# A 30-step loop over 16 streams: GpSimd computes a power one stream ahead, VectorE centres two of eight tiles, and TensorE's bias product becomes narrower

## The chip, the core and the metric

The kernel runs on one core of one Trainium2 chip. The metric is the time of one execution in microseconds (us) on the device. The core has TensorE (PE in the profile; PEld is its loading of weights), VectorE (DVE), ScalarE (ACT), GpSimd (POOL) and SyncE (SP), which issues most of the DMAs. Each engine works through its own list of instructions in order; between engines, order is made by semaphores alone.

## The reference, cut to what matters

`x` and `adj` are 128 matrices of 128 x 128. A graph layer, a 30-step loop, a second graph layer and a layer of experts follow each other, each added to its input. The change is in the loop:

```
def step(h, _):
    h = h + 0.01 * jnp.tanh(h)
    h = h * jax.nn.sigmoid(h)
    h = _layernorm(h, ln_w, ln_b)
    h = jnp.einsum('bsc,dc->bsd', h, W) + b
    return (h, None)
x, _ = jax.lax.scan(step, x, None, length=N_ITERS)      # N_ITERS = 30
```

where `_layernorm` takes off the mean over the 128 channels and multiplies with `rsqrt(var + 1e-5)`.

## The kernel before

All data of the loop stay on the chip. The 128 matrices are 16 streams of 8 tiles of 128 x 128 (`STREAMS`, `TILES`); `values[s]` is a stream's state in SBUF, laid 8 x 128 along the free dimension. Every engine runs its own loop of 16 slots per step, 480 slots in all, each engine with another stream in hand. What orders the work around the change are the lags, in slots: Silu 1, statistics 2, scaling 5, transposes 13, copy and product 14 (`SILU_LAG`, `STATS_LAG`, `SCALE_LAG`, `FLIP_LAG`, `EVAC_LAG`). The first step (`peeled`) and the 16 slots behind the last (`tail`) are written out apart.

In one slot:

- **VectorE** takes the statistics of a stream in four instructions of two tiles each (L690, into `pair_stats`, a ring of 4), multiplies tiles 6 and 7 of an earlier stream with their reciprocal deviation (L756, two instructions, after waiting for `it_pow`), makes variance plus epsilon from the statistics (L694, into `it_vars`, which sets `it_var`), and adds 0.01 times the Tanh to the product (L775; in the first step L771, both of whose inputs are in SBUF).
- **GpSimd** waits for `it_var`, raises the variance to the power -1/2 (L573, 8 numbers per partition, into `it_rstd`), waits for that power (`it_pow`), and multiplies tiles 0 to 5 (`POOL_TILES` = 6) with it (L576).
- **TensorE** transposes the eight tiles of a stream into one of four PSUM buffers (`flip`, L1317), once both scalings and L775 of the slot before are done; then it makes the product of the stream before (`rows`): in each of two PSUM banks the bias as one bf16 product over four tiles, 512 columns (L1323, from `bias_mv`, 4 x 128 wide), and on it, tile by tile, the transposed state times `w_ffn` (L1327, two passes per tile).
- **ScalarE** copies the transposed tiles to SBUF (L1151, `turned`), takes Tanh of a product (L1160) and Silu of a state (L1163).

`w_ffn` holds W times `ln_w`, with the mean over the input channels taken off in each output channel. So the product is the same whether the state's mean has been taken off or not, and none of the scalings takes it off. `bias_mv[0]` holds `W ln_b + b` split into three bf16 pieces in three rows, the others zero; a product with ones adds them up.

Of the kernel before, what the change touches and what calls it, by code (L numbers as in the profile page):

```python
# [6 lines left out]
BF16 = mybir.dt.bfloat16  # L7
# [7 lines left out]
P = 128  # L15
# [3 lines left out]
def network(nc, x, adj, W_w, W_b, a_w, a_b, ln_w, ln_b, F_W, F_b, G_w, G_b,  # L19
# [45 lines left out]
    with ExitStack() as ctx:  # L65
# [43 lines left out]
        pair_stats = [sb(f"pair_stats{j}", [P, TILES // 2, 6]) for j in range(4)]  # L109
# [69 lines left out]
        w_ffn = sb("w_ffn", [P, P])  # L179
        w_mix = sb("w_mix", [P, 2, P])  # L180
        h_bias = sb("h_bias", [P, 3, GW], BF16)
        bias_mv = [sb(f"bias_mv{j}", [P, 4, P], BF16) for j in range(2)]
# [341 lines left out]
        def _(pool):  # L524
# [5 lines left out]
            for j in range(2):  # L530
                nc.gpsimd.memset(bias_mv[j][:, :, :], 0.0)
# [38 lines left out]
            def iteration(base):  # L570
                for s in range(STREAMS):
                    pool.wait_ge(it_var, base + (s + 1))
                    nc.gpsimd.tensor_tensor(it_rstd[s % 8][:, :], it_vars[s % 4][:, :], minus_half[:, 0:TILES],  # L573
                                            ALU.pow).then_inc(it_pow, 1)
# [3 lines left out]

            iteration(0)
            with pool.Fori(STREAMS, STEPS, STREAMS) as q:  # L580
                iteration(q)

# [97 lines left out]
        def _(dve):  # L680
# [46 lines left out]
            link(nc.vector.tensor_tensor(crow[:, 1, 0:D], ring[3][:, 0, :], bias_rows[:, 1, 0:D], ALU.add))  # L727
            for piece in range(3):
# [3 lines left out]
            for piece in range(3):  # L732
# [3 lines left out]
                for j in range(2):  # L736
                    last = nc.vector.tensor_copy(bias_mv[j][row, :, :],
                                                 cpart[row, piece, 1 + j, 0:D].unsqueeze(1).to_broadcast([1, 4, P]))
# [8 lines left out]
            def iteration(base, peeled=False, tail=False, slots=range(STREAMS)):  # L747
                for k in slots:
                    (n, s), (m, r) = stages([STATS_LAG, SCALE_LAG], k, base, peeled, tail)
                    if n is not None:  # L750
                        dve.wait_ge(silu_done, n + 1)
                        statistics(pair_stats[s % 4], values[s]).then_inc(it_stats, 1)
                    if m is not None:
                        dve.wait_ge(it_pow, m + 1)
                        for t in range(POOL_TILES, TILES):
                            last = nc.vector.tensor_scalar(values[r][:, t, :], values[r][:, t, :],  # L756
                                                           it_rstd[r % 8][:, t:t + 1], None, ALU.mult)
                        last.then_inc(it_scaled_v, 1)
                    if n is not None:
                        dve.wait_ge(it_stats, n + 1)  # L760
                        variance(it_vars[s % 4][:, :], pair_stats[s % 4]).then_inc(it_var, 1)
# [378 lines left out]
        def _(act):  # L1140
# [5 lines left out]
            def iteration(base, peeled=False, tail=False, slots=range(STREAMS)):  # L1146
                for k in slots:
                    (n, s), (l, v) = stages([EVAC_LAG, SILU_LAG], k, base, peeled, tail)
                    if n is not None:
                        act.wait_ge(it_flip, n + 1)  # L1150
                        nc.scalar.copy(turned[s % 4], ring[s % 4]).then_inc(it_turned, 1)  # L1151
# [149 lines left out]
        def _(pe):  # L1301
# [18 lines left out]
            def rows(dst, terms, bias=None):  # L1320
                for bank in range(2):
                    if bias is not None:
                        nc.tensor.matmul(dst[:, 4 * bank:4 * bank + 4, :], ones_bf[:, :], bias_mv[bias][:, :, :],  # L1323
# [251 lines left out]
```

## Time and profile before

| | us |
|---|---|
| median of 3 runs (2481.98 to 2483.86) | 2482.62 |
| the profiled execution, its own time | 2483.75 |
| its span, first to last instruction | 2481.9 |
| busy in the span: PE | 2369.7 (95%) |
| DVE | 2068.3 (83%) |
| POOL | 2019.6 (81%) |
| ACT | 1883.0 (76%) |

The span runs from the first instruction to the last; the execution's own time is somewhat longer. Busy shares are averages over stages with different limits. In the timelines an instruction stands with its start, its duration, its engine, line and operation, its tiles with partitions and elements, and how many alike follow each other (x2). TensorE's ends are modelled, since its products are pipelined.

### The profile page before, as it was taken

What the parts mean: (1) busy time and instruction counts of PE and PEld (TensorE: products, weight loads), DVE (VectorE), ACT (ScalarE), POOL (GpSimd) and SP (SyncE); (2) the same over time, 40 slices, a digit from 0 to 9 for tenths busy, and PEclk for the clock granted to TensorE, in tenths of its full rate; (3) what the DMA queues carried; (4) which work ended last, traced back from release to release, by engine and by line L of the source; (5) the groups of instructions that cost most, each with busy time, mean ns of one, the idle gap of its engine ahead of it and who ended that gap; (6) DMA issues with size and microseconds to landing.
All of it is one profiled execution on the core that took longest, in us unless ns stands there. A gap on an engine that the chain in (4) does not pass through costs nothing.

```text
span 2481.9 us, 61267 instructions
## 1 busy us (share of the span) xinstructions
PE 2369.7 (95%) x19696; PEld 2308.8 (93%) x19953; DVE 2068.3 (83%) x5803; ACT 1883.0 (76%) x2317; POOL 2019.6 (81%) x1718
## 2 busy tenths in 40 slices
PE   6929999999999999999999999999998999999999
PEld 6819999999999999999999999999988899999999
DVE  6999999999999999999999999996877344444443
ACT  3889999999999999999999999975654333333333
POOL 5869999999999999999999999997667644444444
PEclk9969999999999999999999999999998999999999
DMA  9200000000000000000000000011334555555554
GB/s 251 90 0 1 0 0 0 0 0 0 0 0 0 0 0 0 0 0 0 0 0 0 0 0 0 0 30 38 114 117 147 198 214 211 210 214 212 208 213 151
DMA packets 124232, 162.43 MB, mean 65 GB/s; under 512 B 14638, under 2 KB 77258, under 8 KB 124144
## 3 DMA queue, kind: packets, MB, share of 16 engines
q1 hardware_dynamic: 115056, 144.26, 17.5%
q0 software_dynamic: 9088, 17.14, 2.0%
q8 instruction: 37, 0.61, 0.1%
q14 instruction: 51, 0.42, 0.1%
HBM read 36.35 MB, written 24.58 MB: 25 GB/s over the span
## 4 chain that ended last, share of the span: by engine, by line
DVE 58%; PE 32%; issue 6%; ACT 2%; POOL 1%; DMA 0%; SPq 0%; DVEq 0%; POOLq 0%; ACTq 0%
DVE pair_stats L690 26%; DVE state L775 20%; PE psum L1505 11%; PE psum L1514 11%; DVE state L756 7%; PE psum L1327 4%; PE psum L1317 2%; DVE it_vars L694 2%; PE psum L1478 1%; ACT state L1168 1%; DVE x_stats L690 1%; DVE resid L802 1%; PE psum L1495 1%; DVE state L771 1%; POOL sorted_rows L622 1%
## 5 line engine op out<-in xcount | busy, mean ns | idle before, releaser
L1327 PEld LDWEIGHTS psum<-w_ffn,turned 128*128 128x128 f32 x7680 | 1009.6, 192 | 36.1
L1327 PE MATMUL psum<-w_ffn,turned 128*128 128x128 f32 x7680 | 1013.1, 275 | 12.8 <-issue 0.2
L573 POOL TENSOR_TENSOR it_rstd<-it_vars,minus_half 128x8 f32<-128x8 f32 x480 | 785.7, 1637 | 0.0
L576 POOL TENSOR_TENSOR state<-state,it_rstd 128x768 f32<-128x768 f32 x480 | 708.2, 1475 | 37.6
L690 DVE BATCH_NORM_STATS2 pair_stats<-state 128x6 f32<-128x256 f32 x1920 | 685.3, 418 | 0.0
L1317 PE MATMUL psum<-ident,state 128*128 128x128 f32 x4352 | 594.0, 280 | 54.8 <-DVE state L771 44.4
L775 DVE SCALAR_TENSOR_TENSOR state<-state,psum 128x1024 f32<-128x1024 f32 x464 | 560.6, 1208 | 0.5 <-ACT state L1160 0.3
L1317 PEld LDWEIGHTS psum<-ident,state 128*128 128x128 f32 x4352 | 476.2, 142 | 71.8 <-issue 54.5
L1163 ACT ACTIVATE state<-state 128x1024 f32<-128x1024 f32 x480 | 512.6, 1068 | 29.3 <-DVE state L771 9.1
L1151 ACT COPY turned<-psum 128x1024 f32<-128x1024 f32 x480 | 485.7, 1012 | 56.9 <-PE psum L1317 19.6
L1160 ACT ACTIVATE state<-psum 128x1024 f32<-128x1024 f32 x464 | 481.3, 1037 | 0.0
L1274 ACT ACTIVATE adjT<-psum 128x512 f32<-128x512 f32 x312 | 186.3, 597 | 284.6 <-PE psum L1505 283.2
L1077 DVE TENSOR_TENSOR resid<-psum,adjT 128x128 f32<-128x128 f32 x312 | 90.9, 291 | 293.6 <-PE psum L1514 293.2
L1505 PE MATMUL psum<-resid,adjT 128*128 128x128 f32 x2496 | 332.4, 276 | 0.0
L1514 PE MATMUL psum<-resid,adjT 128*128 x2496 | 331.8, 276 | 0.3 <-issue 0.2
L756 DVE TENSOR_SCALAR state<-state,it_rstd 128x128 f32<-128x128 f32 x960 | 321.0, 374 | 0.0
L1514 PEld LDWEIGHTS psum<-resid,adjT 128*128 128x128 f32 x2496 | 304.4, 192 | 2.2 <-issue 1.4
L1505 PEld LDWEIGHTS psum<-resid,adjT 128*128 128x128 f32 x2496 | 305.6, 193 | 0.9 <-issue 0.7
L1323 PE MATMUL psum<-bias_mv,ones_bf 128*128 128x512 bf16 x736 | 279.2, 379 | 0.0
L622 POOL DMA_INDIRECT sorted_rows<-state,slot x128 | 124.1, 970 | 78.0 <-issue 52.5
L663 POOL DMA_INDIRECT out_dram<-resid,store_at x144 | 148.9, 1034 | 45.0 <-issue 34.3
L653 POOL TENSOR_TENSOR store_at<-adjT,slab_skip 128x1 int32<-128x1 int32 x84 | 16.2, 193 | 133.3 <-DMA adjT<-sorted_rows 118.4
(236 smaller groups left out, 1844.0 us busy)
## 6 DMA issues: line engine op xcount, KB each, us to landing
adjT<-resid SPq DMA_DIRECT2D x312, 320.0 KB
resid<-in_x_dram SPq DMA_DIRECT2D x16, 512.0 KB, 7.2
state<-in_adj_dram SPq DMA_DIRECT2D x16, 512.0 KB, 7.2
adjT<-sorted_rows SPq DMA_DIRECT2D x91, 66.5 KB, 1.9
resid<-sorted_rows SPq DMA_DIRECT2D x65, 66.5 KB, 1.9
resid<-in_L_ffn_W_dram SPq DMA_DIRECT2D x16, 256.0 KB
adjT_dram<-adjT SPq DMA_DIRECT2D x7, 512.0 KB, 4.5
adjT<-adjT_dram SPq DMA_DIRECT2D x7, 512.0 KB, 3.5
```

Of the source, the lines that this page charges most:

```text
L573: nc.gpsimd.tensor_tensor(it_rstd[s % 8][:, :], it_vars[s % 4][:, :], minus_half[:, 0:TILES], ALU.pow).then_inc(it_pow, 1)
L576: nc.gpsimd.tensor_tensor(values[s][:, 0:POOL_TILES, :], values[s][:, 0:POOL_TILES, :], wide(it_rstd[s % 8][:, 0:POOL_TILES]), ALU.mult).t ...
L690: last = nc.vector.bn_stats(dst[:, i, :], src[:, 2 * i:2 * i + 2, :].rearrange("p t d -> p d t"))
L756: last = nc.vector.tensor_scalar(values[r][:, t, :], values[r][:, t, :], it_rstd[r % 8][:, t:t + 1], None, ALU.mult)
L775: nc.vector.scalar_tensor_tensor(values[k], values[k], 0.01, ring[k % 4], ALU.mult, ALU.add).then_inc(state_read, 1)
L1151: nc.scalar.copy(turned[s % 4], ring[s % 4]).then_inc(it_turned, 1)
L1160: nc.scalar.activation(values[k], ring[k % 4], ACT.Tanh).then_inc(tanh_done, 1)
L1163: nc.scalar.activation(values[v], values[v], ACT.Silu).then_inc(silu_done, 1)
L1317: last = nc.tensor.transpose(dst[:, t, :], src[:, t, :], ident[:, :])
L1327: last = nc.tensor.matmul(dst[:, t, :], stationary(t), moving(t), start=bias is None and m == 0, stop=m == len(terms) - 1, skip_group_chec ...
L1505: last = nc.tensor.matmul(psH[o % 4][:, c, :], w1[:, c * P:(c + 1) * P], turned_T[o // 2 % 4], start=True, stop=True)
L1514: last = nc.tensor.matmul(psY[o % 2], hidden[o % 4][:, c, :], w2_all[:, bass.ds(e, 1), c, :].rearrange("p o d -> p (o d)"), start=c == 0, ...
```

## The change

GpSimd: the power of stream s + 1 comes ahead of the scaling of stream s; one power stands ahead of the loop, and the last step is written out, since nothing follows its last scaling. VectorE: L756 takes the mean of the tile from `pair_stats` (a ring of 8 now, as it is read three slots later) off before it multiplies. ScalarE: the copy of the transposed tiles adds 1.0 to each element. TensorE: for tiles 0 to 5 the bias comes as before, over four tiles in the first bank and over two in the second; tiles 6 and 7 are multiplied with `w_ffn_and_bias`, which is `w_ffn` plus the bias divided by 128 in each row. Their state has mean zero and has had 1.0 added, so the bias comes out of the product itself; for tiles 0 to 5 the added 1.0 falls out, as the columns of `w_ffn` add up to zero. `bias_mv` is one tile wide and read four or two times over. One instruction in the preparation makes `w_ffn_and_bias`.

```
-        pair_stats = [sb(f"pair_stats{j}", [P, TILES // 2, 6]) for j in range(4)]
+        pair_stats = [sb(f"pair_stats{j}", [P, TILES // 2, 6]) for j in range(8)]
...
+        w_ffn_and_bias = sb("w_ffn_and_bias", [P, P])
...
-        bias_mv = [sb(f"bias_mv{j}", [P, 4, P], BF16) for j in range(2)]
+        bias_mv = [sb(f"bias_mv{j}", [P, P], BF16) for j in range(2)]
...
-            def iteration(base):
+            def power(base, s):
+                pool.wait_ge(it_var, base + (s + 1))
+                nc.gpsimd.tensor_tensor(it_rstd[s % 8][:, :], it_vars[s % 4][:, :], minus_half[:, 0:TILES],
+                                        ALU.pow).then_inc(it_pow, 1)
+
+            def iteration(base, end=False):
                 for s in range(STREAMS):
-                    pool.wait_ge(it_var, base + (s + 1))
-                    nc.gpsimd.tensor_tensor(it_rstd[s % 8][:, :], it_vars[s % 4][:, :], minus_half[:, 0:TILES],
-                                            ALU.pow).then_inc(it_pow, 1)
+                    if not end or s + 1 < STREAMS:
+                        power(base, s + 1)
                     pool.wait_ge(it_pow, base + (s + 1))
                     nc.gpsimd.tensor_tensor(values[s][:, 0:POOL_TILES, :], values[s][:, 0:POOL_TILES, :],
                                             wide(it_rstd[s % 8][:, 0:POOL_TILES]), ALU.mult).then_inc(it_scaled, 1)
 
+            power(0, 0)
             iteration(0)
-            with pool.Fori(STREAMS, STEPS, STREAMS) as q:
+            with pool.Fori(STREAMS, STEPS - STREAMS, STREAMS) as q:
                 iteration(q)
+            iteration(STEPS - STREAMS, end=True)
...
+            link(nc.vector.scalar_tensor_tensor(w_ffn_and_bias[:, :], crow[:, 1, 0:D], 1.0 / D, w_ffn[:, :], ALU.mult,
+                                                ALU.add))
...
                 for j in range(2):
-                    last = nc.vector.tensor_copy(bias_mv[j][row, :, :],
-                                                 cpart[row, piece, 1 + j, 0:D].unsqueeze(1).to_broadcast([1, 4, P]))
+                    last = nc.vector.tensor_copy(bias_mv[j][row, :], cpart[row, piece, 1 + j, 0:D])
...
-                        statistics(pair_stats[s % 4], values[s]).then_inc(it_stats, 1)
+                        statistics(pair_stats[s % 8], values[s]).then_inc(it_stats, 1)
                     if m is not None:
                         dve.wait_ge(it_pow, m + 1)
                         for t in range(POOL_TILES, TILES):
-                            last = nc.vector.tensor_scalar(values[r][:, t, :], values[r][:, t, :],
-                                                           it_rstd[r % 8][:, t:t + 1], None, ALU.mult)
+                            mean = pair_stats[r % 8][:, t // 2, 3 * (t % 2) + 1:3 * (t % 2) + 2]
+                            last = nc.vector.tensor_scalar(values[r][:, t, :], values[r][:, t, :], mean,
+                                                           it_rstd[r % 8][:, t:t + 1], ALU.subtract, ALU.mult)
...
-                        nc.scalar.copy(turned[s % 4], ring[s % 4]).then_inc(it_turned, 1)
+                        nc.scalar.activation(turned[s % 4], ring[s % 4], ACT.Copy, bias=1.0).then_inc(it_turned, 1)
...
                         pe.wait_ge(it_turned, m + 1)
-                        rows(ring[r % 4], [(lambda t: turned[r % 4][:, t, :], lambda t: w_ffn[:, :])], bias=0
-                             ).then_inc(product, 1)
+                        for bank in range(2):
+                            biased = range(4 * bank, min(4 * bank + 4, POOL_TILES))
+                            nc.tensor.matmul(ring[r % 4][:, biased[0]:biased[-1] + 1, :], ones_bf[:, :],
+                                             bias_mv[0][:, :].unsqueeze(1).to_broadcast([P, len(biased), P]),
+                                             start=True, stop=False, skip_group_check=True)
+                            for t in biased:
+                                nc.tensor.matmul(ring[r % 4][:, t, :], turned[r % 4][:, t, :], w_ffn[:, :],
+                                                 start=False, stop=True, skip_group_check=True)
+                        for t in range(POOL_TILES, TILES):
+                            last = nc.tensor.matmul(ring[r % 4][:, t, :], turned[r % 4][:, t, :], w_ffn_and_bias[:, :],
+                                                    start=True, stop=True, skip_group_check=True)
+                        last.then_inc(product, 1)
```

The product of the second graph layer, which also uses `rows` with a bias, reads the narrower `bias_mv[1]` four times over.

## Rows read from the trace of the kernel before

**Rows 1.** Stretches: length, busy us (instructions) of PE, PEld, DVE, ACT, POOL; clock; DMA.

```profile
191.00:1647.00 1456.00, 1443.83 (x11825) 1408.41 (x12056) 1455.84 (x3705) 1392.53 (x1391) 1419.74 (x927) 1.00 0.00 0
1647.00:1700.00 53.00, 47.93 (x387) 46.71 (x394) 47.23 (x102) 20.19 (x33) 51.91 (x75) 0.97 0.25 38
```

**Rows 2.** Chain of waits between 1000 and 1060 us, its shares by line.

```profile
by line: DVE pair_stats L690 43.5%; DVE state L775 35.9%; DVE state L756 11.5%; issue 8.5%; DVE it_vars L694 2.4%; DVEq L827 0.2%; DVEq L754 0.1%
```

**Rows 3.** Timeline of GpSimd in the loop: start us, duration us, what.

```profile
1000.37 1.47 POOL L576 TENSOR_TENSOR state<-state,it_rstd 128x768 f32<-128x768 f32 x1
1001.80 1.64 POOL L573 TENSOR_TENSOR it_rstd<-it_vars,minus_half 128x8 f32<-128x8 f32 x1
1003.52 1.47 POOL L576 TENSOR_TENSOR state<-state,it_rstd 128x768 f32<-128x768 f32 x1
```

**Rows 4.** One line's instructions: count, ns min/median/max, first and last start.

```profile
L573 POOL TENSOR_TENSOR it_rstd<-it_vars,minus_half x480: 1631/1637/1736, 151.8 to 1659.2; 128x8 f32<-128x8 f32 x160
...
L576 POOL TENSOR_TENSOR state<-state,it_rstd x480: 1470/1474/1992, 153.5 to 1660.9; 128x768 f32<-128x768 f32 x160
```

**Rows 5.** Timeline of VectorE in the same slots.

```profile
1001.46 0.66 DVE L756 TENSOR_SCALAR state<-state,it_rstd 128x128 f32<-128x128 f32 x2
1002.04 0.16 DVE L694 TENSOR_SCALAR it_vars<-pair_stats 128x8 f32<-128x8 f32 x1
1002.12 1.21 DVE L775 SCALAR_TENSOR_TENSOR state<-state,psum 128x1024 f32<-128x1024 f32 x1
1003.25 1.43 DVE L690 BATCH_NORM_STATS2 pair_stats<-state 128x6 f32<-128x256 f32 x4
1004.60 0.67 DVE L756 TENSOR_SCALAR state<-state,it_rstd 128x128 f32<-128x128 f32 x2
```

**Rows 6.** Timeline of VectorE while the loop fills: pairs of L756.

```profile
161.85 0.47 DVE L756 TENSOR_SCALAR state<-state,it_rstd 128x128 f32<-128x128 f32 x2
...
196.55 0.48 DVE L756 TENSOR_SCALAR state<-state,it_rstd 128x128 f32<-128x128 f32 x2
...
199.63 0.47 DVE L756 TENSOR_SCALAR state<-state,it_rstd 128x128 f32<-128x128 f32 x2
```

**Rows 7.** Timeline of TensorE while the loop fills: two slots' transposes.

```profile
197.19 1.04 PE L1317 MATMUL psum<-ident,state 128*128 128x128 f32 x8
...
200.28 1.04 PE L1317 MATMUL psum<-ident,state 128*128 128x128 f32 x8
```

**Rows 8.** Timeline of ScalarE while the loop fills; in brackets idle time and its end.

```profile
189.01 1.01 ACT L1151 COPY turned<-psum 128x1024 f32<-128x1024 f32 x1 [1.59 <-PE psum L1317]
189.91 1.04 ACT L1160 ACTIVATE state<-psum 128x1024 f32<-128x1024 f32 x1
190.83 1.07 ACT L1163 ACTIVATE state<-state 128x1024 f32<-128x1024 f32 x1
192.09 1.01 ACT L1151 COPY turned<-psum 128x1024 f32<-128x1024 f32 x1 [0.19 <-PE psum L1317]
```

**Rows 9.** Timeline of GpSimd behind the loop.

```profile
1666.36 0.20 POOL L616 COPY state<-ids 128x8 int32<-128x8 int32 x1
1666.51 1.89 POOL L617 TENSOR_TENSOR state<-resid,x_rstd 128x1024 f32<-128x1024 f32 x1
```

**Rows 10.** One line of VectorE in the experts' stage, columns as in rows 4.

```profile
L1070 DVE TENSOR_SCALAR resid<-adjT,row_scales x91: 334/342/409, 1877.0 to 2442.1; 128x128 f32<-128x128 f32 x91
```

**Rows 11.** Timeline of GpSimd while the loop fills: powers beside the pairs of rows 6.

```profile
161.88 1.73 POOL L573 TENSOR_TENSOR it_rstd<-it_vars,minus_half 128x8 f32<-128x8 f32 x1
...
199.70 1.70 POOL L573 TENSOR_TENSOR it_rstd<-it_vars,minus_half 128x8 f32<-128x8 f32 x1
```

**Rows 12.** Groups by shape, TensorE: count, busy us, mean ns of one, idle before.

```profile
L1323 PE MATMUL psum<-bias_mv,ones_bf 128*128 128x512 bf16 x736 | 279.2, 379 | 0.0
...
L1353 PE MATMUL psum<-h_bias,ones_bf 128*128 128x260 bf16 x16 | 4.5, 283 | 0.0
```

**Rows 13.** One line of VectorE, columns as in rows 4.

```profile
L775 DVE SCALAR_TENSOR_TENSOR state<-state,psum x464: 1203/1208/1223, 191.0 to 1646.9; 128x1024 f32<-128x1024 f32 x155
```

More of the change, by code:

```diff
@@ L530, in _ @@
             for j in range(2):
-                nc.gpsimd.memset(bias_mv[j][:, :, :], 0.0)
+                nc.gpsimd.memset(bias_mv[j][:, :], 0.0)
             nc.gpsimd.memset(mean_mat, 1.0 / D)
@@ L760, in iteration @@
                         dve.wait_ge(it_stats, n + 1)
-                        variance(it_vars[s % 4][:, :], pair_stats[s % 4]).then_inc(it_var, 1)
+                        variance(it_vars[s % 4][:, :], pair_stats[s % 8]).then_inc(it_var, 1)
                     if tail:
@@ L1322, in rows @@
                     if bias is not None:
-                        nc.tensor.matmul(dst[:, 4 * bank:4 * bank + 4, :], ones_bf[:, :], bias_mv[bias][:, :, :],
+                        nc.tensor.matmul(dst[:, 4 * bank:4 * bank + 4, :], ones_bf[:, :],
+                                         bias_mv[bias][:, :].unsqueeze(1).to_broadcast([P, 4, P]),
                                          start=True, stop=False, skip_group_check=True)
```

## The prediction

> **What bounds the kernel now.** I read four views: the stretches (which engines are full in which stage), the timelines of GpSimd and VectorE over two slots of the 30-step loop, the same timelines where the loop fills, and the rows that price single instructions. A slot is the work for one stream in one step; there are 480.
>
> The stretches [rows 1] put 1456 of 2482 us into the loop, and there PE, DVE and POOL all stand at 97% or more. Such shares do not tell which engine sets the pace. The chain of waits inside the loop [rows 2] names VectorE alone, but 8.5% of it is "issue": time in which VectorE waited for nothing that the profile shows. So VectorE is not simply full.
>
> GpSimd's timeline [rows 3] answers it. The power starts at 1001.80 and lasts 1.64, to 1003.44; the scaling starts at 1003.52, 0.08 later, since it waits for that power. The scaling of the slot before ended at 1001.84, and the power, whose variance is long there, started 0.04 before that end. So GpSimd is never out of work: 1.64 + 0.08 + 1.47 - 0.04 = 3.15. From the first scaling at 153.5 to the last at 1660.9 are 479 slots [rows 4], 3.147 each: no slot is lost anywhere. GpSimd sets the loop's pace.
>
> VectorE keeps that pace through a stall. Its two scalings (L756) start at 1001.46, take 0.66 together, and the variance behind them starts 0.58 after them [rows 5]. The pair at 196.55 takes only 0.48 [rows 6]. The missing 0.18 ends where GpSimd's scaling ends: 1001.84 in rows 3, against a pair that runs from 1001.46 to 2.12. The waiting pair is released by GpSimd's scaling, slot after slot, though no semaphore joins the two. So VectorE's own slot is 3.147 - 0.19 = 2.95 (2.94 to 2.97).
>
> **PE and ACT.** While the loop fills, TensorE runs without waits: its transposes start at 197.19 and 200.28 [rows 7], so its own slot is 3.09. That is only 0.06 under the pace. ScalarE's copy, Tanh, Silu and the next copy start at 189.01, 189.91, 190.83 and 192.09, 0.19 of it waited [rows 8]: 2.89.
>
> **GpSimd's power a stream ahead.** Nothing is removed from GpSimd; the scaling now waits for a power that finished one instruction earlier. What does a hand-over without a pending wait cost? In the stage after the loop a copy ends at 1666.56 and the scaling behind it, which waits for nothing, starts at 1666.51 [rows 9]; the scaling-to-power hand-over of rows 3 is also -0.04. The trace has no power with a free scaling behind it, so the bounds are -0.05 and 0.00; I take -0.04. GpSimd's slot becomes 1.64 + 1.47 - 0.08 = 3.03 (to 3.07). The power now needs its variance a slot sooner. With VectorE's scaling of stream s released at the end of GpSimd's scaling of s, the power that follows is that of s + 2, whose variance VectorE made a slot before, about 2.7 us earlier. So the new wait is covered as long as VectorE does not fall behind by a slot. Behind it now stands the scaling of s + 1, which TensorE wants only some eight slots later (the lags of 5 and 13 slots in the code).
>
> **Two tiles centred on VectorE.** L756 gets a second per-partition operand and a second operation. The same form on the same 128x128 tile exists in the expert stage: L1070 has a median of 342 ns [rows 10]. One L756 without stall is about 280 ns: the pair of 0.48 with its second instruction starting 0.20 in [rows 6]. So each costs 0.06 more and the slot 0.12 more. The bounds are nothing (only a longer pipeline, hidden by the next start) and 0.14; I take 0.12, since L1070 is the same form. VectorE's own slot becomes 2.95 + 0.12 = 3.07. That is now above GpSimd's 3.03: VectorE becomes the bound, and its 0.19 stall vanishes as GpSimd is no longer late.
>
> The Trainium skill, VectorE: DVE Perf Modes, section The TRN2 errata, prices a VectorE instruction by elements and mode alone (58 + FD/Accel cycles from SBUF). By it the second operand is free and rival A below results; rows 10 against rows 6 speak for a price.
>
> **The port.** With GpSimd faster than VectorE by 0.04 a slot, will they collide? Near the start there are slots in which the pair was early enough to be running when a power started: the pair of 161.85 against the power of 161.88, which took 1.73, and the pair of 199.63 against the power of 199.70, which took 1.70 [rows 6, 11], against 1.64 elsewhere. So an instruction of the pair holds GpSimd back by up to 0.10, without itself getting longer (0.47 for these pairs). That is more than the 0.04 per slot by which GpSimd gains. GpSimd therefore comes up against the pair's tail and is held to VectorE's pace; VectorE does not pay.
>
> **The narrower bias product.** The second bank's product covers 256 columns where it covered 512. A 260-column one takes 283 ns in the first layer, a 512-column one 379 [rows 12], so TensorE saves 0.10: 3.09 - 0.10 = 2.99. This gains nothing by itself; without it TensorE would hold the loop at 3.09. The two tiles' other weights are a different operand of the same shape: no cost. The broadcast read of the bias row keeps the column count: no cost, covered by 0.08 of slack if it has one.
>
> **The copy with a bias** turns from a copy (1.01) into an activation from PSUM (1.04) [rows 8]: 2.89 + 0.03 = 2.92, under 3.07. Without that cover it would cost 0.03 x 463 = 14 us.
>
> **Once only.** One more instruction in the weights' chain and six narrower copies lie under the loads of the first stage. Two powers now precede the first scaling (+1.6), but the old first scaling stretched by 0.5, and behind it the loop waits for TensorE to fill anyway (0.2 left). After the last full slot five pairs remain: +0.6.
>
> **Sum.** L775 runs 464 times from 191.0 to 1646.9 [rows 13], 3.1445 per slot. At 3.07, 463 slots save 463 x 0.0745 = 34.5; less 0.8 once, 33.7. The profiled execution took 2483.75 (span 2481.9), 1.1 above the median of the runs: 2483.75 - 33.7 = 2450.0, and 2449 beside the median of 2482.62.
>
> **The rivals.**
> A. The second operand is free. VectorE's slot stays 2.95, GpSimd binds at 3.03 and VectorE keeps a stall: 463 x 0.1145 = 53 saved, 2430. For it: only start-to-start time counts, and that of L1070 is not in a row. Against it: 342 against 280. Chance 0.15.
>
> B. Slower: the port turns into a loop. If a hiccup of VectorE by more than the 0.1 for which a pair holds GpSimd lets GpSimd's scaling start ahead of the second half of a pair, VectorE stalls for a whole scaling (about 1.4). Then it has lost its slot of lead, and GpSimd's power waits for the variance that comes after the pair: hand-over 0.08, power 1.60 to the next scaling's start, scaling 1.47, then the second L756 0.26 and the variance 0.16 make 3.57 a slot, and each slot's pair again comes in the middle of a scaling. It decides from the first such slot on: with 420 slots left, 420 x 0.425 = 178 lost, 2660; with 200 left, 2568 against 2483 less what was gained before. For it: the stall of rows 5, and that the loop's filling delays VectorE once. Against it: the drift of 0.04 is smaller than the 0.1. Chance 0.10.
>
> The Trainium skill, SBUF — State Buffer, section Who interferes with whom, speaks for B: the pair of ports that VectorE and GpSimd share is held for a whole instruction, and who starts first blocks the other. The stall of rows 5 agrees; no row here shows a stall of a pair as long as those of B.
>
> C. It does not do what it says: the 0.08 behind a power is the engine's own and not the wait's. GpSimd stays at 3.147: 2482, and VectorE's 0.12 eats the stall. Against it: rows 9. Chance 0.08.
>
> **How the numbers follow.** The forecast (VectorE binds at 3.05 to 3.12, 2440 to 2472) has 0.67: its upper part is for pairs and GpSimd getting in each other's way by some hundredths, and for 0.14 in place of 0.12. The range of 2428 to 2470 takes in A and leaves out B, C and a little. 0.2% is 5 us, about what a measurement of this kernel can tell from no change. Faster by more: forecast and A, 0.82. Within: C, 0.07. Slower: B and what I overlook, 0.11.
>
> **What would show it.** Right: the two scalings at about 340 ns each with hardly a stall, VectorE's slot 3.07 with no "issue" piece; GpSimd's scaling starting at the power's end or before, and some 0.04 of GpSimd lost per slot beside a pair; L1323 half with 256 columns; TensorE's transposes waiting for L775's successor a little longer. Wrong: pairs still stretched by 0.1 or more (A), a power waiting for its variance and pairs near 1 us (B), 0.08 still behind the power (C), or TensorE or ScalarE without idle time in the loop.

## The result and the profile after

| | before | after |
|---|---|---|
| executions, us | 2481.26 to 2483.86, median 2482.3 | 2445.05, 2670.93, 2442.69, 2618.03 |
| the profiled one: its time, its span | 2483.75, 2481.9 | 2445.05, 2443.3 |
| ratio, 95% interval | | 0.9846 [0.9825, 0.9867] |

Two of the four executions of the changed kernel are 7% and 9% longer than the other two; this ratio and those below leave such executions out, and what they are is the main question of the experiments. The kernel before does not scatter like this: of its 35 executions, timed beside the kernels here, 34 took 2479.76 to 2485.39; one took 8685.87, and no trace of that one was kept.

The profiled execution is one of the short ones. Its loop, in the columns of [rows 1], and the shares of its chain of waits between 1000 and 1060 us, to set beside [rows 2]:

```profile
189.70:1605.00 1415.30, 1415.30 (x12063) 1373.55 (x12061) 1415.30 (x3708) 1374.29 (x1391) 1415.30 (x927) 1.00 0.00 0
by line: DVE pair_stats L697 45.1%; DVE state L784 35.6%; DVE state L765 14.0%; issue 3.9%; DVE it_vars L701 3.0%; DVEq L836 0.1%; DVEq L762 0.1%
```

Three engines now stand at 100%, and again the shares decide nothing. TensorE among them, without idle time (1415.30 of 1415.30), is something that the prediction had named as a sign of being wrong; the run without the mean, below, answers it. "Issue" has gone from 8.5 to 3.9%: more than half of VectorE's waiting without a visible releaser is gone. Single lines (count, ns min/median/max, first and last start), beside [rows 4] and [rows 13]:

```profile
L573 POOL TENSOR_TENSOR it_rstd<-it_vars,minus_half x480: 1632/1654/2402, 150.5 to 1612.8; 128x8 f32<-128x8 f32 x160
L581 POOL TENSOR_TENSOR state<-state,it_rstd x480: 1464/1470/1607, 154.4 to 1615.9; 128x768 f32<-128x768 f32 x160
L784 DVE SCALAR_TENSOR_TENSOR state<-state,psum x464: 1200/1219/1253, 189.7 to 1603.8; 128x1024 f32<-128x1024 f32 x155
```

L784 (L775 before) now takes (1603.8 - 189.7) / 463 = 3.054 per slot, where it took 3.1445: 41.8 us less. Ahead of its first start 1.3 are saved. Behind its last, the span goes on for 2443.3 - 1603.8 = 839.5 instead of 835.0: 4.5 are given back. Together 38.6, the difference of the spans.

Timelines of GpSimd and VectorE in the loop, beside [rows 3] and [rows 5]:

```profile
1000.39 1.47 POOL L581 TENSOR_TENSOR state<-state,it_rstd 128x768 f32<-128x768 f32 x1
1001.82 1.65 POOL L573 TENSOR_TENSOR it_rstd<-it_vars,minus_half 128x8 f32<-128x8 f32 x1
1003.44 1.47 POOL L581 TENSOR_TENSOR state<-state,it_rstd 128x768 f32<-128x768 f32 x1
...
1001.62 0.62 DVE L765 TENSOR_SCALAR state<-state,pair_stats,it_rstd 128x128 f32<-128x128 f32 x2
1002.12 0.20 DVE L701 TENSOR_SCALAR it_vars<-pair_stats 128x8 f32<-128x8 f32 x1
1002.20 1.25 DVE L784 SCALAR_TENSOR_TENSOR state<-state,psum 128x1024 f32<-128x1024 f32 x1
```

The scaling starts 0.03 before the power's end (1001.82 + 1.65 = 1003.47), no longer 0.08 behind it. The pair starts at 1001.62, 0.20 ahead of the power and 0.24 ahead of the scaling's end (1001.86), and is not stalled: the variance follows 0.50 after it, against 0.58 in [rows 5]. (By the records it runs beside the end of a scaling for 0.24 without loss; no run shows why.) The power has a median of 1654 ns against 1637: a pair that runs holds it back, by about 0.02 per slot.

TensorE's bias product by shape, and ScalarE's copy in the loop, beside [rows 12] and [rows 8]:

```profile
L1398 PE MATMUL psum<-bias_mv,ones_bf 128*128 128x512 bf16 x480 | 182.3, 380 | 0.0
L1398 PE MATMUL psum<-bias_mv,ones_bf 128*128 128x256 bf16 x480 | 131.0, 273 | 0.0
...
1001.57 1.02 ACT L1160 ACTIVATE turned<-psum 128x1024 f32<-128x1024 f32 x1
1002.49 1.03 ACT L1169 ACTIVATE state<-psum 128x1024 f32<-128x1024 f32 x1
```

Behind the loop, two instructions of VectorE stand still beside GpSimd's last scalings:

```profile
1611.30 1.45 DVE L701 TENSOR_SCALAR it_vars<-pair_stats 128x8 f32<-128x8 f32 x1
...
1615.25 2.62 DVE L765 TENSOR_SCALAR state<-state,pair_stats,it_rstd 128x128 f32<-128x128 f32 x2
```

An eight-column variance that takes 0.17 elsewhere takes 1.45, a pair 2.62 instead of 0.59: 3.3 us together, which would account for most of the 4.5. Such blocked instructions decide this change.

### The profile page after: what moved, and what is told of

Its sections match the earlier page's. It is cut to its first block, busy times and chain, and to the rows that moved or that the text cites. A ratio compares the mean times of both kernels' runs of the same rounds, so it can differ in the third digit from the quotient of the medians.

```text
span 2443.3 us, 61534 instructions
## 1 busy us (share of the span) xinstructions
PE 2342.5 (96%) x19952; PEld 2274.4 (93%) x19953; DVE 2032.7 (83%) x5804; ACT 1865.4 (76%) x2317; POOL 2012.7 (82%) x1718
## 4 chain that ended last, share of the span: by engine, by line
DVE 62%; PE 30%; issue 4%; ACT 2%; POOL 1%; DMA 0%; SPq 0%; DVEq 0%; POOLq 0%
DVE pair_stats L697 27%; DVE state L784 20%; PE psum L1534 11%; PE psum L1525 11%; DVE state L765 8%; PE psum L1337 3%; DVE it_vars L701 2%; PE psum L1326 2%; DVE x_stats L697 1%; ACT state L1177 1%; PE psum L1498 1%; DVE resid L773 1%; DVE state L780 1%; PE psum L1515 1%; DVE resid L811 1%
## 5 line engine op out<-in xcount | busy, mean ns | idle before, releaser
L573 POOL TENSOR_TENSOR it_rstd<-it_vars,minus_half 128x8 f32<-128x8 f32 x480 | 794.8, 1656 | 0.1
L1402 PEld LDWEIGHTS psum<-w_ffn,turned 128*128 128x128 f32 x5760 | 758.1, 192 | 23.6
L1402 PE MATMUL psum<-w_ffn,turned 128*128 128x128 f32 x5760 | 774.6, 275 | 0.0
L784 DVE SCALAR_TENSOR_TENSOR state<-state,psum 128x1024 f32<-128x1024 f32 x464 | 566.3, 1220 | 0.0
L1160 ACT ACTIVATE turned<-psum 128x1024 f32<-128x1024 f32 x480 | 491.7, 1024 | 48.9 <-PE psum L1326 8.4
L1169 ACT ACTIVATE state<-psum 128x1024 f32<-128x1024 f32 x464 | 475.1, 1024 | 0.0
L1398 PE MATMUL psum<-bias_mv,ones_bf 128*128 128x512 bf16 x960 | 313.2, 326 | 0.0
L1405 PE MATMUL psum<-w_ffn_and_bias,turned 128*128 128x128 f32 x1920 | 293.1, 275 | 0.0
L765 DVE TENSOR_SCALAR state<-state,pair_stats,it_rstd 128x128 f32<-128x128 f32 x960 | 288.8, 347 | 0.0
L1405 PEld LDWEIGHTS psum<-w_ffn_and_bias,turned 128*128 128x128 f32 x1920 | 253.3, 192 | 0.0
```

The lines of the kernel that those rows point to most:

```text
L784: nc.vector.scalar_tensor_tensor(values[k], values[k], 0.01, ring[k % 4], ALU.mult, ALU.add).then_inc(state_read, 1)
L1160: nc.scalar.activation(turned[s % 4], ring[s % 4], ACT.Copy, bias=1.0).then_inc(it_turned, 1)
L1402: nc.tensor.matmul(ring[r % 4][:, t, :], turned[r % 4][:, t, :], w_ffn[:, :], start=False, stop=True, skip_group_check=True)
L1405: last = nc.tensor.matmul(ring[r % 4][:, t, :], turned[r % 4][:, t, :], w_ffn_and_bias[:, :], start=True, stop=True, skip_group_check=True)
```

## The experiments

In every kernel lines move by a few; the instructions are named by what they do.

**Part by part.** The power moved alone, everything else as before the change:

> The kernel before with GpSimd's power a stream ahead and nothing else. Theory (GpSimd set the pace, its own slot falls to 3.03, TensorE's 3.087 is next): 463 slots times (3.1445 - 3.087) saved, about 2456, TensorE without idle time, VectorE waiting for Tanh, and no scatter, since VectorE's own slot of 2.95 is below GpSimd's. Rival (TensorE is not next): GpSimd's 3.03, 2429. Rival C of the prediction (0.08 stays behind the power): 2482.

```
+                    if not end or s + 1 < STREAMS:
+                        power(base, s + 1)
```

Measured 2469.49 (2467.89 to 2472.79), ratio 0.9946 [0.9929, 0.9962]. Once steady, the loop is as expected, 3.087 per slot, with TensorE alone in its chain. But the first full slot starts at 203.5 instead of 191.0, so 12.5 us of the gain are lost before the loop is full. In this kernel the pair has one per-partition operand and is not stretched:

```profile
1003.91 0.46 DVE L762 TENSOR_SCALAR state<-state,it_rstd 128x128 f32<-128x128 f32 x2
1004.29 0.16 DVE L700 TENSOR_SCALAR it_vars<-pair_stats 128x8 f32<-128x8 f32 x1
```

From the pair to the variance are 0.38, against 0.50 with two operands: the second operand costs 0.12 per slot.

The other two parts without GpSimd's:

> The changed kernel without GpSimd's part: the power directly ahead of its own scaling as before, the two tiles centred and the bias narrower as changed. The text had GpSimd setting the pace at 3.147, with VectorE stalled 0.19 per slot. Theory: GpSimd still sets it, VectorE's extra 0.10 comes out of its stall: 3.145 per slot and 2482, no gain at all from these two parts alone. Rival (a longer pair, still behind the end of the scaling, delays the variance and the power behind it): 3.145 + 0.1 = 3.25 per slot, 2530.

```
-                    if not end or s + 1 < STREAMS:
-                        power(base, s + 1)
+                    pool.wait_ge(it_var, base + (s + 1))
+                    nc.gpsimd.tensor_tensor(it_rstd[s % 8][:, :], it_vars[s % 4][:, :], minus_half[:, 0:TILES],
+                                            ALU.pow).then_inc(it_pow, 1)
```

2482.47 (2480.79 to 2486.35), ratio 1.0004 [0.9995, 1.0014], 3.1445 per slot; none of ten executions is long. The pair still ends with the scaling, with its variance 0.59 behind it (0.58 in [rows 5]):

```profile
1001.78 1.48 POOL L577 TENSOR_TENSOR state<-state,it_rstd 128x768 f32<-128x768 f32 x1
...
1002.92 0.67 DVE L759 TENSOR_SCALAR state<-state,pair_stats,it_rstd 128x128 f32<-128x128 f32 x2
1003.51 0.16 DVE L695 TENSOR_SCALAR it_vars<-pair_stats 128x8 f32<-128x8 f32 x1
```

So where GpSimd sets the pace, the 0.12 comes out of VectorE's stall and costs nothing.

The second operand taken away (the mean of tiles 6 and 7 isn't taken off):

> The changed kernel without taking the mean off in L765's successor (so tiles 6 and 7 lack the centring, and their bias is a little off): one per-partition operand instead of two. Theory (the second operand costs 0.05 to 0.06 each and makes VectorE the bound at 3.05): VectorE's own slot falls to 2.95, GpSimd binds at 3.03, about 2430, pairs stalled as in the kernel before, and no scatter, since VectorE is again the faster of the two. Rival (the second operand is free and something else binds at 3.05): 2444 as before.

```
-                            last = nc.vector.tensor_scalar(values[r][:, t, :], values[r][:, t, :], mean,
-                                                           it_rstd[r % 8][:, t:t + 1], ALU.subtract, ALU.mult)
+                            last = nc.vector.tensor_scalar(values[r][:, t, :], values[r][:, t, :],
+                                                           it_rstd[r % 8][:, t:t + 1], None, ALU.mult)
```

2445.57 (2445.07 to 2446.39), ratio 0.9851 [0.9834, 0.9867]. The loop runs at 3.032, GpSimd's own pace, 10 us shorter than in the changed kernel. So VectorE's second operand sets the 3.054, and TensorE, whose work is the same in both, does not. The time is 15 above the 2430 expected, mostly because the first full slot starts at 202.4, 12.7 us late like that of the power alone.

**A hiccup that is forced.** Rival B at its strongest: two extra statistics (2.7 us) in VectorE's last slot of the first step.

> The changed kernel with two extra statistics of a stream (8 instructions, about 2.7 us, into tiles that nobody reads) on VectorE, once, in the last slot of the first step. Theory (rival B of the prediction: once VectorE has lost its slot of lead, each power waits for the variance behind a pair of scalings that GpSimd's own scaling has just blocked): 3.57 us a slot instead of 3.05 from there on, 460 slots, so 2444 + 240 = about 2680 in every execution, pairs of L765's successor near 1 us each, powers with idle time ahead of them. Rival (the long executions of the changed kernel have another cause than the port): 2444 + 3 = 2447.

```
+                        if peeled and k == STREAMS - 1:
+                            for j in range(2):
+                                statistics(spare_stats[j], values[s])
```

2685.37 (2682.94 to 2685.49), ratio 1.0814 [1.0796, 1.0832]; 3.571 per slot from the first full one to the last. GpSimd and VectorE in the loop (in brackets idle time and its end):

```profile
1001.66 1.48 POOL L582 TENSOR_TENSOR state<-state,it_rstd 128x768 f32<-128x768 f32 x1
1003.63 1.64 POOL L574 TENSOR_TENSOR it_rstd<-it_vars,minus_half 128x8 f32<-128x8 f32 x1 [0.50 <-DVE it_vars L702]
...
1002.38 1.10 DVE L769 TENSOR_SCALAR state<-state,pair_stats,it_rstd 128x128 f32<-128x128 f32 x2
1003.40 0.16 DVE L702 TENSOR_SCALAR it_vars<-pair_stats 128x8 f32<-128x8 f32 x1
```

The pair starts 0.72 after a scaling; its second half stands until the scaling ends at 1003.14; the variance comes behind it, and GpSimd's power waits 0.50 for that variance. Then the scaling follows the power, and the next pair again comes in its middle. One hiccup of 2.7 us costs 240.

**An attempt to open the loop** by making the variance ahead of the pair:

> The changed kernel with the variance of the slot before made ahead of the pair of scalings, not behind it. Theory (the loop of B closes only because the variance stands behind the blocked pair): about 2444 in every execution, 3.05 a slot, no execution above 2455. Rival (the long executions come from elsewhere): some executions above 2600 as with the changed kernel. A third: VectorE now runs differently against GpSimd, and the price of the order itself shows as some us.

```
+                    if u is not None:
+                        dve.wait_ge(it_stats, u + 1)
+                        variance(it_vars[v % 4][:, :], pair_stats[v % 8]).then_inc(it_var, 1)
...
-                    if n is not None:
-                        dve.wait_ge(it_stats, n + 1)
-                        variance(it_vars[s % 4][:, :], pair_stats[s % 8]).then_inc(it_var, 1)
```

2515.08 (2512.14 to 2519.79), ratio 1.0127 [1.0111, 1.0144]; the theory's 2444 failed. 3.21 per slot, all along:

```profile
1002.15 1.47 POOL L581 TENSOR_TENSOR state<-state,it_rstd 128x768 f32<-128x768 f32 x1
1003.73 1.67 POOL L573 TENSOR_TENSOR it_rstd<-it_vars,minus_half 128x8 f32<-128x8 f32 x1
...
1003.35 0.30 DVE L701 TENSOR_SCALAR it_vars<-pair_stats 128x8 f32<-128x8 f32 x1
```

Now the variance itself, 128x8 elements, stands until the scaling ends (1003.62), and the power follows it. So a scaling blocks not the pair alone but the variance as well: both kinds of TENSOR_SCALAR that VectorE has in the loop.

**The changed kernel again**, unaltered:

> The changed kernel itself, unaltered, five more times. Theory (two steady modes of the loop, and the start decides which): every execution has either 3.054 us per slot and a time near 2444, or falls at some point into the loop of power, scaling, second half of a pair and variance, 3.571 per slot, and then lies between 2445 and 2684, by the number of slots that are left (2444 + 0.517 per slot); nothing lies outside. Rival (the long executions are something outside of this kernel, a disturbance of the chip): their times scatter anywhere, and a trace of one shows the same order of work with all instructions longer.

2448.92, 2445.12, 2443.33, 2443.52, 2669.24 and 2593.31; ratio of the first four 0.9844 [0.983, 0.9858]. None is outside the bounds, and with the four of above 4 of 10 are long. Neither trace of this kernel is of a long one. The next run has one.

**The bias product wide again**, and, unforced, the long execution:

> The changed kernel with the bias product over all eight tiles again, 2 x 512 columns, tiles 6 and 7 on the old weights. The text said that the narrower product gains nothing by itself but that TensorE would hold the loop at 3.09 without it. Theory: 3.087 per slot, as where only the power was moved, 463 x 0.033 = 15 more, 2459; with the start lost as in that run (12 us) 2471. Rival (TensorE has slack that its transposes' starts do not show, the narrowing is worth nothing): 3.054 per slot and 2444.

```
-                        for bank in range(2):
-                            biased = range(4 * bank, min(4 * bank + 4, POOL_TILES))
...
-                        last.then_inc(product, 1)
+                        rows(ring[r % 4], [(lambda t: turned[r % 4][:, t, :], lambda t: w_ffn[:, :])], bias=0
+                             ).then_inc(product, 1)
```

2680.72, 2673.42, 2674.83 and 2457.76. The last is the theory's 2459 and, one execution, prices the narrowing at 13 us; the first, profiled, shows how the steady order is lost. VectorE, then GpSimd, from the last slot of the first step:

```profile
190.94 0.61 DVE L765 TENSOR_SCALAR state<-state,pair_stats,it_rstd 128x128 f32<-128x128 f32 x2
...
191.91 1.22 DVE L784 SCALAR_TENSOR_TENSOR state<-state,psum 128x1024 f32<-128x1024 f32 x1 [0.28 <-ACT state L1169]
...
194.40 0.59 DVE L765 TENSOR_SCALAR state<-state,pair_stats,it_rstd 128x128 f32<-128x128 f32 x2
...
234.52 0.59 DVE L765 TENSOR_SCALAR state<-state,pair_stats,it_rstd 128x128 f32<-128x128 f32 x2
235.03 1.65 DVE L701 TENSOR_SCALAR it_vars<-pair_stats 128x8 f32<-128x8 f32 x1
...
239.07 1.10 DVE L765 TENSOR_SCALAR state<-state,pair_stats,it_rstd 128x128 f32<-128x128 f32 x2
```

```profile
191.12 1.67 POOL L573 TENSOR_TENSOR it_rstd<-it_vars,minus_half 128x8 f32<-128x8 f32 x1
...
194.19 1.63 POOL L573 TENSOR_TENSOR it_rstd<-it_vars,minus_half 128x8 f32<-128x8 f32 x1
...
233.57 1.63 POOL L573 TENSOR_TENSOR it_rstd<-it_vars,minus_half 128x8 f32<-128x8 f32 x1
235.17 1.47 POOL L581 TENSOR_TENSOR state<-state,it_rstd 128x768 f32<-128x768 f32 x1
...
240.32 1.64 POOL L573 TENSOR_TENSOR it_rstd<-it_vars,minus_half 128x8 f32<-128x8 f32 x1 [0.49 <-DVE it_vars L701]
```

Read it in four steps. At 190.94 the pair starts 0.18 ahead of the power, which takes 1.67: GpSimd is held. At 191.91 the first product comes late and VectorE loses time: 0.28 by the row's bracket, about 0.4 from pair to pair (3.46 to 194.40, where a slot takes 3.06 to 3.09). Now the power (194.19) starts ahead of the pair, takes 1.63, and nothing holds GpSimd. It goes at its own pace, (233.57 - 194.19) / 13 = 3.03, against VectorE's (234.52 - 194.40) / 13 = 3.086, and gains 0.057 a slot. After 13 slots the scaling of 235.17 catches the variance of 235.03, which stands for 1.65; VectorE's lead is gone, the next pair takes 1.10, and from there on it is the loop of the forced hiccup.

What made the first product late in this trace can be read from the stretches. Of the changed kernel's short execution, then of this one (columns as in [rows 1]; the clock is the one ahead of the last two numbers):

```profile
183.00:185.00 2.00, 2.00 (x11) 1.85 (x10) 2.00 (x6) 1.88 (x3) 2.00 (x3) 0.52 0.00 0
185.00:187.00 2.00, 2.00 (x20) 1.99 (x20) 2.00 (x8) 1.83 (x2) 2.00 (x2) 1.00 0.03 8
```

```profile
185.00:187.00 2.00, 2.00 (x11) 1.84 (x10) 2.00 (x6) 1.89 (x3) 2.00 (x3) 0.50 0.00 0
187.00:189.00 2.00, 2.00 (x15) 1.90 (x15) 2.00 (x7) 1.64 (x2) 2.00 (x2) 0.77 0.00 0
```

TensorE stood idle for 43 us in the one and 44 in the other before the first transposes of the loop, and begins them at half its clock (1.2 GHz). In the short execution the full 2.4 GHz is granted at about 185, in the long one at about 188. The long one's loop began 1.8 later (first transposes at 180.69, against 178.87), so the clock comes some 1.2 later in the order of work. More of the first product is made at the low clock, the transposes behind it end late, and with them ScalarE's copy and Tanh, for which the first L784 waits: Tanh ends 11.19 behind the first transposes (191.88), against 10.52 in the short one (189.39), whose addition starts 10.84 behind them (189.71) without a wait. About 0.1 of this is the wider product itself.

Could the narrow product come as late? In one trace of it below (the small hiccup with the wait) the clock is 0.50 until 186, with the first transposes at 178.78, and Tanh ends 11.09 behind them (189.87), 0.25 more than those 10.84. In the changed kernel that would use up the pair's lead of 0.20. That it did so in the long executions no trace shows.

An estimate for the changed kernel's own rates: GpSimd gains 3.054 - 3.03 = 0.024 to 0.027 a slot. From 0.18 behind the scaling's end, where the pair was at 194.40, to 0.91, where the variance was caught, are 0.73, or about 28 slots: some 440 of the 480 would be left, and 2444 + 440 x 0.517 = 2671. Three long executions of it or of its nearest variant (below) took 2669.24, 2670.93 and 2670.33. The other two, 2618.03 and 2593.31, would fit an order lost later, with 337 and 289 slots left; what set them off was not seen.

**A small hiccup**, one statistics instruction instead of eight:

> The changed kernel with one extra statistics instruction (0.35 us) in VectorE's last slot of the first step, into a spare tile. Theory (the trace of the run with the wide bias, at this kernel's rates): in the steady loop the pair starts 0.21 before the end of GpSimd's scaling and 0.16 before the power, and holds the power back; 0.34 late, it starts 0.13 behind the scaling's end and holds nothing. GpSimd then goes at its own 3.027 against VectorE's 3.054 and gains 0.027 a slot, until the pair starts 0.9 behind the scaling's end and the next scaling catches the variance behind it: 0.77 / 0.027 = 28 slots of 3.054, then 3.571. With some 440 slots left: 2444 + 440 x 0.517 = 2672 (2665 to 2680) in every execution. Rival 1 (a small delay is made good, only a large one closes the loop): 2444 in about half of the executions, as without it. Rival 2 (the delay closes the loop at once, as the large one did): 2684, 3.571 from the first slot on.

```
+                            nc.vector.bn_stats(spare_stats[0][:, 0, :],
+                                               values[s][:, 0:2, :].rearrange("p t d -> p d t"))
```

2447.08, 2441.63, 2444.93 and 2670.33; ratio of the first three 0.9847 [0.9825, 0.9868]. The theory's "every execution" failed; it is as without the hiccup. The trace of a short one shows why:

```profile
186.30 1.64 POOL L574 TENSOR_TENSOR it_rstd<-it_vars,minus_half 128x8 f32<-128x8 f32 x1
187.90 1.70 POOL L582 TENSOR_TENSOR state<-state,it_rstd 128x768 f32<-128x768 f32 x1
189.56 1.79 POOL L574 TENSOR_TENSOR it_rstd<-it_vars,minus_half 128x8 f32<-128x8 f32 x1
...
186.46 0.60 DVE L769 TENSOR_SCALAR state<-state,pair_stats,it_rstd 128x128 f32<-128x128 f32 x2
...
187.04 1.23 DVE L784 SCALAR_TENSOR_TENSOR state<-turned,state 128x1024 f32<-128x1024 f32 x1
```

The hold is lost as intended: the power of 186.30 starts ahead of the pair of 186.46. But in the first step the addition (here L784, L780 in the changed kernel) has both inputs in SBUF, runs from 187.04 to about 188.3, and holds the scaling up (1.70); the power behind it is held by the next pair (1.79), and the order is back. The addition of the later steps has one input in PSUM and holds nothing. So the delay was put where it is made good; the same delay within the loop was not tried.

**The scaling waits for VectorE's pair** of the stream before, which in the steady order is long done:

> The changed kernel, and GpSimd's scaling of a stream waits until VectorE's pair of the stream before is done. In the steady loop that pair ends some 1.2 us before the scaling starts, so the wait is free there: 3.054 per slot. Theory (the long executions come from a scaling that starts ahead of the second half of a pair): no pair can meet a scaling any more, so the slow loop cannot close, every execution is near 2444 (2440 to 2450), none above 2460. Rival (something else makes the executions long): long ones remain, about one in two. Second rival (the wait itself costs a hand-over of 0.08 on GpSimd): 3.027 + 0.08 = 3.11 per slot, 2470 in every execution.

```
+                    if s > 0 or not (isinstance(base, int) and base == 0):
+                        pool.wait_ge(it_scaled_v, base + s)
                     pool.wait_ge(it_pow, base + (s + 1))
```

2443.06 (2440.13 to 2446.86, five executions), ratio 0.984 [0.9827, 0.9853], 3.054 per slot; none long. With the large hiccup:

> As the run before, with the two extra statistics at the end of the first step that held VectorE up by 2.7 us and made the changed kernel take 2685. Theory: GpSimd waits once for the late pair, VectorE stays ahead in the order, and only the delay itself remains: 2444 + 2.7 = 2447, 3.054 per slot. Rival (a hiccup leads to the slow loop whichever way the scaling waits): 3.571 per slot and 2685.

2442.77 (2442.33 to 2443.89, four), ratio 0.9839 [0.9824, 0.9853], 3.054 per slot: 243 us less than the same hiccup without the wait. Behind the hiccup the trace shows the wait at work once, as GpSimd idles 1.53 until VectorE's pair is done:

```profile
189.88 2.47 POOL L584 TENSOR_TENSOR state<-state,it_rstd 128x768 f32<-128x768 f32 x1 [1.53 <-DVE state L771]
```

With the small one:

> The same small delay, and GpSimd's scaling waits until VectorE's pair of the stream before is done. Theory: GpSimd gains on VectorE for some 15 slots, then its scaling waits for the pair in each slot and can go no further; or the hold is found again at once: 3.054 per slot either way and 2444 in every execution. Rival (a scaling right behind the pair blocks the variance that follows the pair, 1.4 each slot): between 3.2 and 3.6 per slot, 2510 or more.

2442.94 (2442.41 to 2447.70, four), ratio 0.9844 [0.9827, 0.9862]. Its trace makes the delay good through the first step's addition, as that without the wait did (scaling 1.70, power 1.80), so this run says nothing of the wait. In all, none of 13 is long, where without the wait 5 of 14 were; if the wait did nothing, all five would fall on that side with a chance of 2.5%. That the wait undoes a large hiccup is shown. How it acts on the slow drift is not: at 234.52 the pair was done some 0.06 before the scaling of 235.17 started, so a wait for that pair would barely have been felt there. A wait for the variance would be the stricter one; it wasn't tried.

**The same wait with the power moved alone**, for the late start:

> The power a stream ahead alone (2469 with a first full slot 12.5 us late), and GpSimd's scaling waits until VectorE's pair of the stream before is done. Theory (the late start came from scalings in the first step that blocked VectorE's variance, since GpSimd had run past the pair): the order of the first step is kept, the first full slot starts at 191 again, 3.087 per slot behind it: 2457. Rival (the late start has another cause): 2469 as before.

2466.92 (2466.55 to 2468.96), ratio 0.9941 [0.9923, 0.9959]; the first full slot still starts at 202.5. The theory failed. In the first step:

```profile
158.73 0.46 DVE L764 TENSOR_SCALAR state<-state,it_rstd 128x128 f32<-128x128 f32 x2
159.11 1.44 DVE L702 TENSOR_SCALAR it_vars<-pair_stats 128x8 f32<-128x8 f32 x1
160.46 1.21 DVE L779 SCALAR_TENSOR_TENSOR state<-turned,state 128x1024 f32<-128x1024 f32 x1
...
158.94 1.59 POOL L582 TENSOR_TENSOR state<-state,it_rstd 128x768 f32<-128x768 f32 x1
160.48 2.76 POOL L572 TENSOR_TENSOR it_rstd<-it_vars,minus_half 128x8 f32<-128x8 f32 x1
```

The scaling starts beside its own pair (1.59: held a little) and catches the variance (1.44); the addition that follows, started 0.02 before the power, then blocks the power (2.76). Each blocks the other in turn, 4.2 per slot, until the addition with one input in PSUM takes over. The pair was not what met the scaling, so a wait for it can't help. Why the changed kernel's loop isn't late shows where its first scaling meets the first pair:

```profile
154.16 1.76 DVE L765 TENSOR_SCALAR state<-state,pair_stats,it_rstd 128x128 f32<-128x128 f32 x2
...
154.38 1.47 POOL L581 TENSOR_TENSOR state<-state,it_rstd 128x768 f32<-128x768 f32 x1
```

The scaling comes 0.22 behind the pair's start, much as above (0.21). But the second half of a pair with two operands starts 0.25 behind the first (half of 0.50), with one operand 0.19 (half of 0.38). So here it is that half that stands, once (1.76), and not the variance; two slots later the order is the steady one.

## Why the prediction was right, and where it was not

- **GpSimd sets the pace before; its stall on VectorE.** Right: the power alone moved takes the loop from 3.145 to TensorE's 3.087, and centring and narrowing without it change nothing.
- **The hand-over and GpSimd's 3.03.** Right: -0.03 behind the power for the -0.04 taken; 3.03 wherever GpSimd ran free (13 slots of the wide-bias run, and 3.032 with the mean left out). Rival C is gone.
- **The second operand.** Right: 0.12 taken, 0.50 - 0.38 = 0.12 measured. Rival A falls with it. By the Trainium skill, VectorE: DVE Perf Modes, The TRN2 errata, one instruction takes 58 + FD/Accel cycles at 0.96 GHz (its elements over the factor of its mode); with 128 elements that is, as an estimate, 0.19 at a factor of 1 and 0.13 at 2. The one-operand pair's 0.38 for two agrees with the first; the two-operand pair's 0.50 agrees with neither.
- **VectorE's slot.** The sum's main term, 463 x 0.0745 = 34.5, was mis-sized: the slot is 3.054, not 3.07, and the loop gained 41.8. The text read the stall from durations, 0.66 against 0.48, and took 0.19. From start to start, the variance follows a stalled pair after 0.59 (the mean of 159 slots between 400 and 900 us) and a free one after 0.38: the stall was 0.21, and VectorE's slot without it 2.93, just under the 2.94 to 2.97 given. 2.93 + 0.12 is the 3.05 found.
- **TensorE and ScalarE.** Right: the narrow product saves 0.107 (380 - 273 ns, 0.10 taken) and without it TensorE holds 3.087. One sign given for "wrong" came up all the same, TensorE without idle time in the loop; it told nothing, as the same work of TensorE passes at 3.032 (the ends of its products are modelled). ScalarE's copy takes 1.02 (1.04 taken) and stays under the pace.
- **Once only.** Mis-sized: 0.8 us of loss taken, 3.2 found, 1.3 won ahead of the loop and 4.5 lost behind it, where a variance and a pair are caught by GpSimd's last scalings. The two mis-sizes, 7.3 and 2.4 against each other, are the 4.9 between the 2450.0 worked out for the profiled execution and its 2445.05; that the two lie so near is in part luck.
- **The port.** The step that failed for the long executions. "GpSimd therefore comes up against the pair's tail and is held to VectorE's pace" is true as long as the pair starts ahead of the power, by 0.20 in the steady loop. Once VectorE is late by more, nothing in the loop holds GpSimd; it was no matter of the drift being smaller than 0.1, as the text weighed it against rival B.
- **Rival B.** Its loop exists, slot for slot: 3.571 measured, 3.57 worked out. Its way in differs, in the one unforced case that a trace shows: the scaling first catches the variance, after a drift, not the second half of a pair at once. And its chance was far too small: 4 of 10 executions of the changed kernel are long, by their times such losses, against 0.10. The forecast range, 2428 to 2470, holds for the short ones alone. Over the ten, the changed kernel's mean is 2522, longer than the 2482 of before; short ones gain 1.55%, long ones lose 4.5 to 7.6%. The trace of before held both halves of the warning: the first L775 waits 0.31 for ScalarE while the loop fills (the delay of VectorE that the text named), and only a slot's order, not a semaphore, kept GpSimd behind.

```profile
190.99 1.22 DVE L775 SCALAR_TENSOR_TENSOR state<-state,psum 128x1024 f32<-128x1024 f32 x1 [0.31 <-ACT state L1160]
```

The Trainium skill, SBUF — State Buffer, Who interferes with whom, says that a tensor_scalar can enter a mode that takes the port pair shared with GpSimd for itself, and that a VectorE instruction with two SBUF inputs contends with a GpSimd one that reads SBUF, while one with at most one SBUF input, outside those modes, doesn't. The traces agree in each case: variance and pair blocked (1.65 and 1.10, where 0.16 and 0.59 are usual), the statistics not (1.43 beside a scaling in [rows 5]); the first step's addition holds GpSimd (1.70 and 2.76), the later one, with an input in PSUM, doesn't (the power takes 1.64 beside it in [rows 3] and [rows 5]). Read against the list of VectorE's instructions, this would have pointed to the variance as well.

Left open: what lost the steady order in the executions of 2618 and 2593, whether the changed kernel's long executions of 2669 to 2671 began with the low clock as the wide-bias one did, and what the added wait does in a drift.

## What to carry to other kernels

Where two engines block each other and no semaphore orders the blocked pair, a steady trace may show only one of several steady orders: ask what returns the loop to it after a delay of a few tenths, and, if nothing does, let the faster engine wait for the slower one explicitly, which cost nothing here in the good order. Forcing one hiccup, large enough, told here in a single run that a second, slower order exists; a small one, put where it was made good, did not. Time such a change often enough to see how many executions end up in it.

## What was not expected of the hardware

A TENSOR_SCALAR of 128x8 elements (0.16 us) beside a GpSimd scaling takes 1.44 to 1.65, to the scaling's end; it was caught even where it had started 0.14 ahead of the scaling (235.03 against 235.17). A GpSimd power beside a VectorE addition with two SBUF inputs took 2.76 instead of 1.63. Both by the recorded starts: within 0.14 they do not tell which of the two instructions came first.
